# Combine weights kept in DRAM, six expert weight buffers in place of four, and experts without loops, in a transformer block with soft experts

### Which function is being tuned?

```python
h = einsum("bnd,ed->bne", patches(x, 16), Wp) + bp                # 64 x 196 x 192
h = layernorm(h + attention(h))                                   # 12 heads of 16, sigmoid scores
xn = rms_norm(h, norm_weight)
tok = l2_normalize(xn); sl = l2_normalize(slots) * scale[:, None]
logits = einsum("sd,btd->bst", sl, tok)                           # 64 slots
dispatch_w, combine_w = softmax(logits, -1), softmax(logits, -2)
y = einsum("btd,bst->bsd", xn, dispatch_w)
y = gelu(einsum("sio,bsi->bso", fc1_weight, y) + fc1_bias)        # 192 -> 768 for each slot
y = einsum("sio,bsi->bso", fc2_weight, y) + fc2_bias              # 768 -> 192
out = layernorm(h + einsum("bsd,bst->btd", y, combine_w))
```

### Which lines change?

The combine weights of a pair of images go from PSUM to one of two SBUF tiles, from there to DRAM, and are loaded again in the last stage into `cst`, where GpSimd's copy was. The expert weights have rings of six in place of four; in the second stage twelve transfers of weights are issued, one every second pair of images, in place of eight, one every third. The experts' steps of PE and SyncE are written out without loops, with the same order inside a step. Neighbouring tokens 2p and 2p+1 lie on partition p, in place of p and 98 + p: the host orders the tokens of `x` so, and each partition writes 384 contiguous elements of an image in place of twice 192.

```diff
@@ -75,6 +75,7 @@
 SLOTS_AT = 4
+WRING = 6
 LCOEF_AT = 10
...
@@ -139,6 +140,7 @@

+    c_dram = nc.dram_tensor("combine_weights", (NPAIR, 128, NTOK), F32, kind="Internal").ap()
     r_dram = nc.dram_tensor("residual_rows", (IMG2, TP, 4 * D), F32, kind="Internal").ap()
...
@@ -174,10 +176,9 @@
         big = Layout(arena, tab.at)
-        comb = big.take(128, NPAIR, NTOK)
         yT, yT_lo = big.take(128, NB, NS), big.take(128, NB, NS)
         w1_s, w2_s = [], []
-        for _ in range(RING):
+        for _ in range(WRING):
             w1_s.append(big.take(128, 3, 2, F // 2))
...
@@ -208,6 +209,7 @@
         ones = p2.take(128, NTOK)
+        comb = [p2.take(128, NTOK) for _ in range(2)]
         zs = [p2.take(128, NTOK) for _ in range(2)]
...
@@ -231,7 +233,7 @@
         sd4, rs4, nm4 = ([p4.take(TP, 4) for _ in range(RING)] for _ in range(3))
-        p4w = Layout(arena, big.at - RING * (3 * F + 2 * FK * D))
+        p4w = Layout(arena, big.at - WRING * (3 * F + 2 * FK * D))
         ob = [p4w.take(TP, 4, D) for _ in range(RING)]
...
@@ -273,16 +275,18 @@
              "yT_done", "yT_ready"))
-        w1_in = [sem(f"w1_in{u}") for u in range(RING)]
-        w2_in = [sem(f"w2_in{u}") for u in range(RING)]
+        w1_in = [sem(f"w1_in{u}") for u in range(WRING)]
+        w2_in = [sem(f"w2_in{u}") for u in range(WRING)]
+        c_out = [sem("c_out0"), sem("c_out1")]
+        c_in = [sem(f"c_in{u}") for u in range(RING)]
         y2_biased = sem("y2_biased")
...
         y2_in = [sem(f"y2_in{u}") for u in range(RING)]
-        (cst_ready, cm_done, st4_ready, mv4_ready, sd4_ready, rs4_ready, nm4_ready, ob_ready) = (
-            sem(n) for n in ("cst_ready", "cm_done", "st4_ready", "mv4_ready", "sd4_ready",
+        (cm_done, st4_ready, mv4_ready, sd4_ready, rs4_ready, nm4_ready, ob_ready) = (
+            sem(n) for n in ("cm_done", "st4_ready", "mv4_ready", "sd4_ready",
                              "rs4_ready", "nm4_ready", "ob_ready"))
...
@@ -298,7 +302,7 @@

-        out_v = out.rearrange("b (t p) d -> p (b t) d", p=TP)
+        out_v = out.rearrange("b (p t) d -> p b (t d)", t=TT)
         block = ctx.enter_context(nc.Block())
...
@@ -347,24 +351,31 @@

-            def load_w1(j):
-
-                if later(j, RING):
-                    sp.wait_ge(fc1_done, j.n - RING + 1)
-                sp.dma_start(w1_s[j.ring].rearrange("p g h f -> p (g h f)"),
-                             w1[bass.ds(j.n, 1)].rearrange("a p w -> (a p) w")).then_inc(w1_in[j.ring], 16)
-
-            def load_w2(j):
-
-                if later(j, RING):
-                    sp.wait_ge(fc2_done, j.n - RING + 1)
-                sp.dma_start(w2_s[j.ring].rearrange("p s k d -> p (s k d)"),
-                             w2[bass.ds(j.n, 1)].rearrange("a p w -> (a p) w")).then_inc(w2_in[j.ring], 16)
+            def load_w1(n):
+
+                if n >= WRING:
+                    sp.wait_ge(fc1_done, n - WRING + 1)
+                sp.dma_start(w1_s[n % WRING].rearrange("p g h f -> p (g h f)"), w1[n]).then_inc(w1_in[n % WRING], 16)
+
+            def load_w2(n):
+
+                if n >= WRING:
+                    sp.wait_ge(fc2_done, n - WRING + 1)
+                sp.dma_start(w2_s[n % WRING].rearrange("p s k d -> p (s k d)"), w2[n]).then_inc(w2_in[n % WRING], 16)
+
+            def store_c(n):
+                sp.wait_ge(comb_ready, n + 1)
+                sp.dma_start(c_dram[n], comb[n % 2]).then_inc(c_out[n % 2], 16)

...
                              ).then_inc(y2_out[j.par], 16)
+
+            def load_c(i):
+                if later(i, RING):
+                    sp.wait_ge(cm_done, i.n - RING + 1)
+                sp.dma_start(cst[i.ring], c_dram[bass.ds(i.n, 1)].rearrange("a p n -> (a p) n")).then_inc(c_in[i.ring], 16)

...
@@ -379,33 +390,35 @@
                 load_r(ringed(0, n))
-                k = n // 3 - 2
-                if n % 3 == 0 and 0 <= k < 2 * RING:
-                    (load_w1, load_w2)[k % 2](ringed(0, k // 2))
+                if n >= 8:
+                    store_c(n - 8)
+                k = n // 2 - 2
+                if n % 2 == 0 and k < 2 * WRING:
+                    (load_w1, load_w2)[k % 2](k // 2)
+            for n in range(NPAIR - 8, NPAIR):
+                store_c(n)
             sp.wait_ge(yT_ready, NPAIR)
...

-            def step(j):
-                n = j.n if isinstance(j.n, int) else None
-                if n is None or 2 <= n and n + 2 < NPAIR:
-                    load_w2(moved(j, 2))
-                if n is None or n + 5 < NPAIR:
-                    load_w1(moved(j, 5))
-                if n is None or n >= 2:
-                    store_y2(moved(j, -2))
-
-            load_w1(ringed(0, RING))
-            for u in range(RING):
-                step(ringed(0, u))
-            with sp.Fori(1, NPAIR // RING - 2) as i:
-                for u in range(RING):
-                    step(ringed(i, u))
-            for n in range(NPAIR - 2 * RING, NPAIR):
-                step(ringed(0, n))
+            def step(n):
+                if 2 <= n < NPAIR - WRING + 2:
+                    load_w2(n + WRING - 2)
+                if n < NPAIR - WRING - 1:
+                    load_w1(n + WRING + 1)
+                if n >= 2:
+                    store_y2(at(n - 2))
+
+            load_w1(WRING)
+            for n in range(NPAIR):
+                step(n)
             for u in range(RING):
                 load_rq(ringed(0, u))
-            store_y2(ringed(0, NPAIR - 2))
-            store_y2(ringed(0, NPAIR - 1))
+            store_y2(at(NPAIR - 2))
+            for s in c_out:
+                sp.wait_ge(s, 16 * (NPAIR // 2))
+            for u in range(RING):
+                load_c(ringed(0, u))
+            store_y2(at(NPAIR - 1))

...
@@ -422,6 +435,7 @@
                     load_rq(ringed(i, u))
+                    load_c(ringed(i, u))
                     load_y2(ringed(i, u))
...
@@ -713,18 +727,18 @@
                     pe.wait_ge(hid_ready, j.n - 1)
-                pe.wait_ge(w1_in[j.ring], 16 * (j.turn + 1))
+                pe.wait_ge(w1_in[j.n % WRING], 16 * (j.n // WRING + 1))
                 for half in range(2):
...
                         mm(bank(2 * j.par + half)[64 * s:64 * s + 64, 0:F // 2], yst[j.par][:, s, :],
-                           w1_s[j.ring][:, s, half, :], start=True, stop=False)
+                           w1_s[j.n % WRING][:, s, half, :], start=True, stop=False)

...
                         last = mm(bank(2 * j.par + half)[64 * s:64 * s + 64, 0:F // 2], yst_lo[j.par][rows, s, :],
-                                  w1_s[j.ring][rows, 2, s, :], start=False, stop=True)
+                                  w1_s[j.n % WRING][rows, 2, s, :], start=False, stop=True)
                 last.then_inc(fc1_done, 1)
...
@@ -739,34 +753,28 @@
                     pe.wait_ge(y2_ready, j.n)
-                pe.wait_ge(w2_in[j.ring], 16 * (j.turn + 1))
+                pe.wait_ge(w2_in[j.n % WRING], 16 * (j.n // WRING + 1))
                 for k in range(FK):
...
                         last = mm(bank(6)[64 * s:64 * s + 64, 0:D], hidT[j.par][:, k, 64 * s:64 * s + 64],
-                                  w2_s[j.ring][:, s, k, :], start=k == 0, stop=k == FK - 1)
+                                  w2_s[j.n % WRING][:, s, k, :], start=k == 0, stop=k == FK - 1)
                 last.then_inc(fc2_done, 1)

-            def expert(j):
-                ahead = moved(j, 1)
-                if not isinstance(j.n, int) or ahead.n < NPAIR:
-                    fc1_main(ahead)
-                if later(j, 2):
-                    fc2(moved(j, -2))
-                if not isinstance(j.n, int) or ahead.n < NPAIR:
-                    fc1_rest(ahead)
-                hidden_transposed(j)
-
-            fc1_main(ringed(0, 0))
-            fc1_rest(ringed(0, 0))
-            for u in range(RING):
-                expert(ringed(0, u))
-            with pe.Fori(1, NPAIR // RING - 1) as i:
-                for u in range(RING):
-                    expert(ringed(i, u))
-            for n in range(NPAIR - RING, NPAIR):
-                expert(ringed(0, n))
-            fc2(ringed(0, NPAIR - 2))
-            fc2(ringed(0, NPAIR - 1))
+            def expert(n):
+                if n < NPAIR - 1:
+                    fc1_main(at(n + 1))
+                if n >= 2:
+                    fc2(at(n - 2))
+                if n < NPAIR - 1:
+                    fc1_rest(at(n + 1))
+                hidden_transposed(at(n))
+
+            fc1_main(at(0))
+            fc1_rest(at(0))
+            for n in range(NPAIR):
+                expert(n)
+            fc2(at(NPAIR - 2))
+            fc2(at(NPAIR - 1))

...
@@ -780,7 +788,7 @@
                 pe.wait_ge(y2_biased, i.n + 1)
-                pe.wait_ge(cst_ready, i.n + 1)
+                pe.wait_ge(c_in[i.ring], 16 * (i.turn + 1))
                 for t in range(TT):
...
@@ -919,8 +927,9 @@
                 act.wait_ge(e_done, p.n + 1)
```

(12 more changed lines are left out.)

### What did one profiled run look like?

One profiled execution on the slowest core, in us unless ns is written; L12 is line 12 of the kernel. 1 busy time (PEld: TensorE's weight loads), 2 busy tenths in 40 slices (PEclk: granted clock), 3 DMA queues, 4 the chain that ended last, 5 costly groups with the idle time before them and its releaser, 6 DMA issues.

```text
span 1279.2 us, 31675 instructions
## 1 busy us (share of the span) xinstructions
PE 1198.4 (94%) x12098; PEld 787.7 (62%) x12098; DVE 490.8 (38%) x1682; ACT 683.2 (53%) x1226; POOL 97.2 (8%) x234
## 2 busy tenths in 40 slices
PE   6999999999999999999999999859999998988996
PEld 3566666666666666666666666536666455555774
DVE  1143233323332433243234323355788222122565
ACT  1555555555555555455555555536999432323476
POOL 0000000000000000000000000000000111110663
PEclk9999999999999999999999999965999999999798
DMA  5121112111211211121112110033451699997696
GB/s 181 39 96 48 47 51 90 47 47 59 82 47 47 74 67 47 47 94 47 47 50 91 47 47 20 11 110 112 162 173 52 238 421 422 420 422 285 186 273 203
DMA packets 50307, 161.52 MB, mean 126 GB/s; under 512 B 6006, under 2 KB 28448, under 8 KB 37984
## 3 DMA queue, kind: packets, MB, share of 16 engines
q1 hardware_dynamic: 37280, 151.41, 32.5%
q10 hardware_dynamic: 12992, 9.64, 2.5%
HBM read 138.61 MB, written 22.41 MB: 126 GB/s over the span
## 4 chain that ended last, share of the span: by engine, by line
PE 76%; ACT 9%; DMA 9%; issue 3%; DVE 1%; ACTq 1%; SPq 0%; POOL 0%; DVEq 0%; POOLq 0%
PE psum L516 13%; PE psum L443 11%; DMA slot_outputs<-arena 8%; PE psum L532 7%; PE psum L453 5%; PE psum L460 5%; ACT arena L987 4%; PE psum L464 4%; PE psum L497 4%; PE psum L547 4%; PE psum L570 3%; PE psum L575 3%; PE psum L745 2%; PE psum L502 2%; PE psum L719 2%
## 5 line engine op out<-in xcount | busy, mean ns | idle before, releaser
L816 ACT ACTIVATE arena<-psum,arena 98x784 f32<-98x784 f32 x384 | 330.1, 913 | 305.1 <-PE psum L516 305.1
L516 PE MATMUL psum<-arena 32*98 32x196 f32 x3072 | 177.5, 344 | 8.7 <-ACT arena L816 8.7
L516 PEld LDWEIGHTS psum<-arena 32*98 32x98 f32 x3072 | 114.7, 159 | 77.6 <-issue 76.4
L1102 DVE TENSOR_TENSOR arena<-psum,arena 98x384 f32<-98x384 f32 x64 | 32.7, 554 | 335.9 <-PE psum L575 335.9
L443 PE MATMUL psum<-arena 128*128 128x392 f32 x384 | 145.6, 515 | 9.9 <-DMA arena<-in_wv_lo 8.8
L443 PEld LDWEIGHTS psum<-arena 128*128 128x128 f32 x384 | 68.7, 192 | 66.5 <-issue 20.8
L532 PE MATMUL psum<-arena 98*32 98x196 f32 x2048 | 99.9, 335 | 0.0
L1086 DVE TENSOR_SCALAR arena<-psum,arena 64x392 f32<-64x392 f32 x64 | 43.5, 679 | 101.1 <-PE psum L464 100.6
L745 PE MATMUL psum<-arena 128*64 128x192 f32 x768 | 69.4, 328 | 12.7 <-issue 9.9
L532 PEld LDWEIGHTS psum<-arena 98*32 98x32 f32 x2048 | 60.4, 110 | 32.6 <-issue 13.2
L745 PEld LDWEIGHTS psum<-arena 128*64 128x64 f32 x768 | 57.2, 136 | 32.4 <-issue 28.9
(11 more groups left out here) (121 smaller groups left out, 1778.0 us busy)
## 6 DMA issues: line engine op xcount, KB each, us to landing
arena<-in_w SPq DMA_DIRECT2D x64, 1152.0 KB, 11.6
arena<-in_x SPq DMA_DIRECT2D x32, 1176.0 KB, 5.2
arena<-residual_rows SPq DMA_DIRECT2D x64, 294.0 KB
residual_rows<-arena SPq DMA_DIRECT2D x32, 294.0 KB
out<-arena ACTq DMA_DIRECT2D x32, 294.0 KB
slot_outputs<-arena SPq DMA_DIRECT2D x32, 96.0 KB, 11.0
arena<-slot_outputs SPq DMA_DIRECT2D x64, 48.0 KB, 3.9
arena<-in_wp SPq DMA_DIRECT2D x1, 576.0 KB, 6.2
```

The source lines that it names most:

```text
L516: last = mm(ps_sc[0:TP, c, t * NTOK:(t + 1) * NTOK], k_s[rows, cols(i, t)], qm[p.par][g][rows, i * NTOK:(i + 1) * NTOK], start=True, stop= ...
L816: fn(dst.rearrange("p a t n -> p a (t n)"), ps_sc[0:TP, strips, 0:TWO], ACT.Sigmoid, bias=abias, scale=float(D) ** -0.5).then_inc(sig_done, 1)
```

### What were the times without the change?

| | before |
|---|---|
| times of three runs | 1279.0, 1336.48, 1278.1 us |
| median | 1279.0 us |
| profiled execution, its own time | 1280.96 us |
| its span | 1279.2 us |
| PE / PEld busy | 1198.4 / 787.7 us |
| ACT / DVE / POOL busy | 683.2 / 490.8 / 97.2 us |
| queue of SyncE (q1) | 37280 packets, 151.41 MB |
| queue of ScalarE (q10) | 12992 packets, 9.64 MB |

### What was expected?

The expert stage was taken as bound by weight transfer. From 1279.0 us, minus 1.7 for two faster steps plus 0.3 for late loads gave 1277.6; ACT's output issue might give 0.5, so 1277 us, range 1264 to 1283.

### What happened to the run time?

Run time went up by 2.0%.

| | before | changed |
|---|---|---|
| median of six runs | 1278.16 us | 1326.10 us |
| all runs | 1279.0, 1336.48, 1278.1, 1277.61, 1278.22, 1266.3 | 1324.88, 1334.87, 1333.02, 1304.72, 1327.31, 1296.16 |
| profiled execution, its own time | 1280.96 us | 1324.88 us |
| its span | 1279.2 us | 1323.1 us |
| POOL busy | 97.2 us | 87.9 us |

The changed kernel is slower. The ratio to before is 1.0202, with a 95% interval of 1.0121 to 1.0283.

What follows compares the result with a forecast made beforehand.

Steps and rivals of the forecast that it cites:

- the stores and the added weight loads fall where DMA has room: Before the experts: combine-weight stores and four more weight loads fit in spare DMA; ACT may wait, plus 0 to 1 us.
- six weight buffers 1.7 us and not 16: Expert stage: slot-output stores keep 5.85 us a pair; only two steps at 5.02 us save 1.7 us, not 16.
- four small loads ahead of the last slot store 0.3 us: End of the experts: four loads ahead of the last slot-output store may add 0.3 us.
- combine stay at its pace: Last stage: combine keeps ACT's and PE's pace, 2.5 us a pair, with DMA share staying about 0.91.
- strongest way to slower: Combine: added load saturates DMA, 0.6 us more for 32 pairs; with stalls before experts 1305 us; chance of slower 0.02.

### Why was the prediction wrong?

The main cause of the slower kernel (medians 1326.10 and 1278.16 us) is that it stores the combine weights from only two tiles. ScalarE has to wait for such a store, PE (TensorE) stands still behind it, and its granted clock falls from 1.00 to 0.50 (from 2.4 to 1.2 GHz). That the two tiles are the cause is shown by the times. Ten runs with two tiles, six of the changed kernel and four of one with only the weight transfers of before, took 1296.16 us or more. Of eight runs with four tiles and all the transfers of the change, seven took 1283.62 us or less and one 1337.02. With four tiles and nothing else changed the kernel took 1275.91 us (ratio to before 0.9974, interval 0.9883 to 1.0066); with two tiles and only the weight transfers of before, 1323.67 us (1.0255, 1.0154 to 1.0355).

The path through the clock is read from the traces. A store is issued one pair of images after its tile is written, and has one more pair, 3.93 us, to land. Its queue often holds a weight load of 1152 KB in front of it; landings ran from 1.7 to 5.8 us. ScalarE waited twice in the profiled execution, 3.3 us in all; each time PE stood still for over 1.2 us and the clock was at 0.50 within 3 us. At 0.50 a pair of images takes 6.26 us and PE is the bound; at 1.00 it takes 3.93. The 42 us lost in that stage are made up so:

- After the second fall nine pairs ran at the low clock: 9 x 2.33 = 21 us.
- The eight pairs before it, with both standstills and the short first fall, took 36.4 us in place of 31.4: 5 us.
- Six pairs before any wait for a store ran at the low clock, since the clock rose at 937 us in place of 900: 14 us. The kernels with four combine tiles, and the one with two tiles and four weight buffers, rose at about 900. What held the rise in this one execution is open.
- The rest, about 2 us, lies at the two ends of the stage.

So 26 to 28 us follow the waits, and 14 are not explained. No other execution of the changed kernel was profiled, but the one with two tiles and four weight buffers, 1313.95 us, had four waits, and a fall after each of the three longest.

With ScalarE held 1.5 us at five pairs in the kernel before, four runs took 1269.81 to 1336.68 us, two of them over 1327, where seven of before took 1263.63 to 1281.29 and one of thirteen others 1336.48. In the profiled execution one such delay of four was followed by a fall, of 4 us. A delay alone can be followed by a fall; that it costs most of the stage is not shown.

How the steps of the prediction fared:

- It let the stores and the added weight loads fall where DMA has room, with at most a wait of ScalarE for one of two tiles now and then, plus 0 to 1 us. This is the step that failed, in its size. The wait was foreseen and was small, 3.3 us, but it was priced as the time that it takes. What followed it through the clock cost 26 to 28 us. The room was there on the average of the stage (DMA share 0.43), and that said nothing of one store behind one weight load.
- It gave six weight buffers 1.7 us and not 16, since two tiles of slot outputs set the pace. The mechanism held. The stall by the store of the slot outputs came back, at 5.83 us a pair, though two pairs more of weights were in SBUF. At the end DMA fell to 0.37 and 0.15 of its time while PE still had steps to do:

```profile
1190.00:1200.00 10.00, 7.94 (x74) 4.86 (x72) 1.61 (x3) 2.94 (x4) 1.45 (x4) 1.00 0.84 319
1200.00:1210.00 10.00, 10.00 (x94) 6.07 (x94) 2.64 (x4) 3.31 (x4) 0.80 (x3) 1.00 0.37 137
1210.00:1220.00 10.00, 9.98 (x100) 6.82 (x98) 3.60 (x5) 3.46 (x6) 0.85 (x1) 1.00 0.15 36
```

  The 1.7 us did not come: first to last fc2 took 1.8 us more than before, with one step of 7.3 us where VectorE waited 6.04 us for a store, and with four combine tiles it took 166.4 us, as before. With four tiles of slot outputs as well, the same stretch took 157.3 us and the kernel 1264.29. So 9 of the 16 us were there to be had, and the two tiles kept them.
- It gave four small loads ahead of the last slot store 0.3 us. They went with 2.1 us from the last fc2 to the first combine matmul: that store landed after 3.88 us in place of 1.73. The loads of the residual rows stand ahead of it too, as they did before, and no run took them apart.
- It let combine stay at its pace, and it did. The profiled execution had 92.5 us in place of 94.5, but three others with the same combine stage took 94.5 to 95.1, so nothing clear was gained by taking away GpSimd's copy and by longer output rows.
- Its strongest way to slower was that combine saturates DMA, 1305 us. Combine did not: its DMA share was 0.83. The time came from the wait that the sum held to be harmless, and neither the range nor the rival had a clock in it, though the profile of before shows the clock at 0.50 for the first 50 us of that stage. The cost of a pair at either clock, 3.93 and 6.26 us, was there to be read. An estimate from them: 24 pairs more at the low clock cost 24 x 2.33 = 56 us, which is 1335 us for the whole kernel. The longest runs of before, of the changed kernel, of those with four combine tiles and with four weight buffers, and of the one with ScalarE held lie at 1334.87 to 1337.02 us; none of them was profiled.

The Trainium skill, page "TensorE: Matmul & The Clock Gate", section "HAM oscillation — how this bites in real kernels", describes a clock that drops again and again because PE waits for DMA between bursts. The trace agrees in kind and not in size: the waits in the page's example last 3 to 5 us, and here PE stood still for 1.32 us before the clock went to 0.50. It waited for a copy of ScalarE that came late because ScalarE had waited for the store.

### What carries over to other kernels?

Where a stage is much slower at the low clock, price a new wait by what the clock costs after it, and not by its own length: after a wait of 2.1 us nine pairs ran at the low clock, 21 us. A buffer that empties through a queue shared with large loads needs tiles enough to cover its slowest landing and the steps until its store is issued. Two tiles left 3.93 us for landings of up to 5.8 us; with four tiles landings ran up to 7.1 us and no wait was seen. A deeper ring gives nothing while another ring in the same loop sets the pace, so look for the wait that ends last before deepening one.

### What did the runs show of the hardware that was not expected?

A standstill of PE of 1.2 to 1.4 us was followed by a clock of 0.50 in both falls of the changed kernel and in the three of the kernel with two tiles and four weight buffers; after one of 0.61 us the clock held. With ScalarE held 1.5 us PE stood still for 0.59 us at most, and the clock fell after one delay of four. The low clock lasted from some 4 us (956 to 960) to 60 us (974 to 1034) in the changed kernel, and in the long stay PE was busy all the time. Executions of one and the same kernel spread along with their clock: with ScalarE held, 1269.81 us at a mean clock of 0.980 and 1336.68 us at 0.906. A wait can also hide in the state that it causes: in the changed kernel's trace a pair takes 6.26 us at the low clock, longer than the longest landing of 5.8 us, and there ScalarE did not wait for a store once.
